# A mixture-of-experts layer with its first matmul transposed and its first weights fetched per row tile

## The diff under test

The first layer is made with the hidden index on the partitions, from weights as the stationary operand in 16 pieces of 128 x 128, so that its result after the gelu is what the second layer takes. The transposes G and their copies on VectorE go away. The first layer's weights are no longer held: SyncE reads the owner of each tile and fetches that expert's 1 MB into one of three buffers. The second layer's weights are loaded where the first layer's were. The row tiles are 39 instead of 40, the loop is written out, the output stores are issued by GpSimd, and the copy of the turned input moves from ScalarE to VectorE.

```diff
-ROW_TILES = -(-((CHOSEN * TOKENS + MOE * (P - 1)) // P) // 2) * 2
+ROW_TILES = (CHOSEN * TOKENS + MOE * (P - 1)) // P
...
-        xsT, hidden, hiddenT = st.sb("xsT", [P, KC, P]), st.sb("hidden", [P, HIDDEN]), st.sb("hiddenT", [P, FC, P])
+        xs, y, hiddenT = ([st.sb(f"{n}{i}", shape) for i in range(2)]
+                          for n, shape in (("xs", [P, DIM]), ("y", [P, DIM]), ("hiddenT", [P, FC, P])))
+        w1 = [st.sb(f"w1_{i}", [P, KC, HIDDEN]) for i in range(EXPERT_WEIGHTS)]
+        xsT = [st.sb(f"xsT{i}", [P, KC, P]) for i in range(2)]
...
+                weights = a["L1_ffn_w1"].rearrange("e (k p) f -> e p k f", p=P)
+
+                def load(j):
+                    after(sp, s_turn, j - 1)
+                    sp.dma_start(xs[j % 2][:, :], source[j]).then_inc(s_xs[j % 2], 16)
+                    e = owner(sp, j)
+                    after(sp, s_h, 2 * (j - EXPERT_WEIGHTS + 1))
+                    sp.dma_start(w1[j % EXPERT_WEIGHTS][:, :, :],
+                                 weights[bass.ds(e, 1)].rearrange("a p k f -> (a p) k f")).then_inc(
+                                     s_w1[j % EXPERT_WEIGHTS], 16)
+
+                for j in range(ROW_TILES):
+                    load(j)
...
+            def _(pool):
                 target = outs.rearrange("(t p) d -> t p d", p=P)
-
-                def one_tile(m, j):
-                    return m[j] if isinstance(j, int) else m[bass.ds(j, 1)].rearrange("a p d -> (a p) d")
-
-                def load(j, p):
-                    sp.dma_start(xs[p][:, :], one_tile(source, j)).then_inc(s_xs[p], 16)
-
-                def store(j, p):
-                    sp.dma_start(one_tile(target, j), y[p][:, :]).then_inc(s_stored[p], 16)
-
-                for j in range(2):
-                    load(j, j)
-                with sp.Fori(0, ROW_TILES // 2 - 1) as i:
-                    for p in range(2):
-                        j = 2 * i + p
-                        ahead, now, done = sp.snap(j + 2), sp.snap(j), sp.snap(j + 1)
-                        sp.wait_ge(s_turn, done)
-                        load(ahead, p)
-                        sp.wait_ge(s_y_sb, done)
-                        store(now, p)
-                for j in (ROW_TILES - 2, ROW_TILES - 1):
-                    sp.wait_ge(s_y_sb, j + 1)
-                    store(j, j % 2)
+                for j in range(ROW_TILES):
+                    pool.wait_ge(s_y_sb, j + 1)
+                    pool.dma_start(target[j], y[j % 2][:, :]).then_inc(s_stored[j % 2], 16)
...
+                def hidden(j):
+                    pe.wait_ge(s_xsT, j + 1)
+                    pe.wait_ge(s_w1[j % EXPERT_WEIGHTS], 16 * (j // EXPERT_WEIGHTS + 1))
+                    for n in range(2):
+                        after(pe, s_hiddenT, 2 * (j - 1) + n + 1)
+                        for f in range(FC // 2):
+                            at = (n * (FC // 2) + f) * P
                             for k in range(KC):
-                                mm = nc.tensor.matmul(h_ps[n][:, :], xsT[:, k, :],
-                                                      res.w1[:, bass.ds(e * KC + k, 1), n * 512:(n + 1) * 512].rearrange("p a f -> p (a f)"),
+                                mm = nc.tensor.matmul(h_ps[n][:, f * P:(f + 1) * P],
+                                                      w1[j % EXPERT_WEIGHTS][:, k, at:at + P], xsT[j % 2][:, k, :],
                                                       start=k == 0, stop=k == KC - 1)
-                            mm.then_inc(s_h, 1)
...
-                    elif what == "G":
-                        for n in range(2):
-                            pe.wait_ge(s_hidden, 2 * j + n + 1)
-                            pe.wait_ge(s_hiddenT, 2 * j)
-                            for f in range(4):
-                                at = n * 4 + f
-                                mm = nc.tensor.transpose(g_ps[n][:, f * P:(f + 1) * P],
-                                                         hidden[:, at * P:(at + 1) * P], res.ident[:])
-                            mm.then_inc(s_g, 1)
...
+                def out(j):
+                    e = owner(pe, j)
+                    pe.wait_ge(s_hiddenT, 2 * (j + 1))
+                    after(pe, s_y_sb, j - 1)
+                    for f in range(FC):
+                        mm = nc.tensor.matmul(y_ps[j % 2][:, 0:DIM], hiddenT[j % 2][:, f, :],
+                                              res.w2[:, bass.ds(e * FC + f, 1), :].rearrange("p a d -> p (a d)"),
+                                              start=f == 0, stop=f == FC - 1)
+                    mm.then_inc(s_y, 1)
+
+                pe.wait_ge(res.moe_loaded, 16)
+                for j in range(2):
+                    turned(j)
+                hidden(0)
+                for j in range(ROW_TILES):
+                    if j + 1 < ROW_TILES:
+                        hidden(j + 1)
+                    if j + 2 < ROW_TILES:
+                        turned(j + 2)
+                    out(j)
...
+                for j in range(ROW_TILES):
+                    after(act, s_y, j - 1)
+                    for n in range(2):
+                        act.wait_ge(s_h, 2 * j + n + 1)
+                        half = hiddenT[j % 2][:, n * (FC // 2):(n + 1) * (FC // 2), :]
+                        nc.scalar.activation(half.rearrange("p f q -> p (f q)"), h_ps[n][:, :],
+                                             ACT.Gelu_apprx_tanh).then_inc(s_hiddenT, 1)
...
 
-def load_experts(sp, res, a, which):
-
-    if which == 0:
-        sp.dma_start(res.w1[:], a["L1_ffn_w1"].rearrange("e (k p) f -> p (e k) f", p=P)).then_inc(res.moe_loaded, 16)
-    else:
-        sp.dma_start(res.w2[:], a["L1_ffn_w2"].rearrange("e (k p) d -> p (e k) d", p=P)).then_inc(res.moe_loaded, 16)
+def load_experts(sp, res, a):
+
+    sp.dma_start(res.w2[:], a["L1_ffn_w2"].rearrange("e (k p) d -> p (e k) d", p=P)).then_inc(res.moe_loaded, 16)
...
-        res.w1 = moe.sb("w1", [P, MOE * KC, HIDDEN])
+        res.w2 = moe.sb("w2", [P, MOE * FC, DIM])
-            cross_attention(nc, res, "x1", a["ctx_T"], cross[1], None, lambda sp: load_experts(sp, res, a, 0))
+            cross_attention(nc, res, "x1", a["ctx_T"], cross[1], None, lambda sp: load_experts(sp, res, a))
         if "e" in stages:
-            res.w2 = moe.sb("w2", [P, MOE * FC, DIM])
-            self_attention(nc, res, a, lambda sp: load_experts(sp, res, a, 1))
```

More of the change, by code:

```diff
@@ L1357, in _, with self_attention @@
                 dve.wait_ge(s_stats, TILES)
-def self_attention(nc, res, a, prefetch):
+def self_attention(nc, res, a):
     with ExitStack() as ctx:
@@ L1402, in _ @@
                 sp.dma_start(block_mask[:], a["block_mask"]).then_inc(s_mask, 16)
-                prefetch(sp)
                 sp.wait_ge(s_mask, 16)
@@ L1700, in _, with moe_experts @@
                 dve_step(nc.vector.tensor_copy(res.owner[:], owner[:]))
-MOE_ORDER = ["X1", "G0", "H1", "Y0"]
-def moe_experts(nc, res, rows, outs):
+EXPERT_WEIGHTS = 3
+def moe_experts(nc, res, a, rows, outs):
     with ExitStack() as ctx:
         st = Stage(nc, ctx, "moe")
-        xs = [st.sb(f"xs{i}", [P, DIM]) for i in range(2)]
-        y = [st.sb(f"y{i}", [P, DIM]) for i in range(2)]
-        xsT, hidden, hiddenT = st.sb("xsT", [P, KC, P]), st.sb("hidden", [P, HIDDEN]), st.sb("hiddenT", [P, FC, P])
[L1714 to L1717, removed]
-        s_xs, s_stored = ([st.sem(f"{n}{i}") for i in range(2)] for n in ("xs", "stored"))
[L1720 to L1737, removed]
@@ new lines, in moe_experts @@
+        xs, y, hiddenT = ([st.sb(f"{n}{i}", shape) for i in range(2)]
+                          for n, shape in (("xs", [P, DIM]), ("y", [P, DIM]), ("hiddenT", [P, FC, P])))
+        w1 = [st.sb(f"w1_{i}", [P, KC, HIDDEN]) for i in range(EXPERT_WEIGHTS)]
+        xsT = [st.sb(f"xsT{i}", [P, KC, P]) for i in range(2)]
+        x_ps = st.ps("x")
+        h_ps, y_ps = ([st.ps(f"{n}{i}") for i in range(2)] for n in ("h", "y"))
+        s_turn, s_xsT, s_h, s_hiddenT, s_y, s_y_sb = (st.sem(n) for n in ("turn", "xsT", "h", "hiddenT", "y", "y_sb"))
@@ L1739, in moe_experts, with owner @@
+        s_xs, s_stored = ([st.sem(f"{n}{i}") for i in range(2)] for n in ("xs", "stored"))
+        s_w1 = [st.sem(f"w1_{i}") for i in range(EXPERT_WEIGHTS)]
+        def owner(eng, j):
+            return eng.value_load(res.owner[0:1, j:j + 1], min_val=0, max_val=MOE - 1)
         with nc.Block() as block:
@@ L1767, in _ @@
+                for j in range(ROW_TILES):
+                    load(j)
+            @block.gpsimd
+            def _(pool):
+                target = outs.rearrange("(t p) d -> t p d", p=P)
+                for j in range(ROW_TILES):
+                    pool.wait_ge(s_y_sb, j + 1)
+                    pool.dma_start(target[j], y[j % 2][:, :]).then_inc(s_stored[j % 2], 16)
                 for p in range(2):
-                    sp.wait_ge(s_stored[p], 16 * (ROW_TILES // 2))
```

(49 more changed lines are left out.)

## The computation

```python
def _L1_ffn_ref(x, gate_w, w1, w2):          # w1 (8, 256, 1024), w2 (8, 1024, 256)
    gate_probs = jax.nn.softmax(jnp.einsum('bnd,de->bne', x, gate_w), axis=-1)
    top_k_probs, top_k_idx = jax.lax.top_k(gate_probs, 2)
    top_k_weights = top_k_probs / jnp.sum(top_k_probs, axis=-1, keepdims=True)
    comb = jnp.sum(jax.nn.one_hot(top_k_idx, 8) * top_k_weights[..., None], axis=2)
    h = jax.nn.gelu(jnp.einsum('bnd,edf->benf', x, w1))
    expert_out = jnp.einsum('benf,efd->bend', h, w2)
    return jnp.einsum('bne,bend->bnd', comb, expert_out)

x = x + _L1_ffn_ref(_layernorm(x, axis=-1), L1_ffn_gate_w, L1_ffn_w1, L1_ffn_w2)
```

## Baseline

| what | value |
|---|---|
| time, median of 3 runs | 2036.88 us (2034.97 to 2037.85) |
| the profiled execution | 2036.28 us, span 2034.5 us |
| TensorE busy over the span | 1754.1 us, 86% |
| first and last start of a first-layer matmul (L1786) | 1656.8 and 1973.5 us |
| last start of a second-layer matmul (L1804) | 1982.8 us |
| stretch 1672 to 1968 us: TensorE busy, granted clock, DMA | 296.00 us, 1.00, 33 GB/s |
| stretch 1590 to 1656.5 us (end of the router): TensorE busy | 3.10 us |
| stretch 1984 to 2034.5 us (combining): TensorE busy | 0.00 us |

### Its profile

One profiled execution on the slowest core, in us unless ns is written; L12 is line 12 of the kernel. 1 busy time (PEld: TensorE's weight loads), 2 busy tenths in 40 slices (PEclk: granted clock), 3 DMA queues, 4 the chain that ended last, 5 costly groups with the idle time before them and its releaser, 6 DMA issues. The chain is left out here.

```text
span 2034.5 us, 44343 instructions
## 1 busy us (share of the span) xinstructions
PE 1754.1 (86%) x16840; PEld 1236.3 (61%) x16841; DVE 1068.0 (52%) x2766; ACT 589.3 (29%) x1378; POOL 258.0 (13%) x328
## 2 busy tenths in 40 slices
PE   4999997699995499999999979999976249999990
PEld 2777765599984455555555537777755227677660
DVE  3666666466754356666666646666656302222223
ACT  2555554244431200000000025555543011111110
POOL 1101010255550000000000011101100320000005
PEclk9999999699998599999999989999987569999995
DMA  3101110500000000000000011101426110100104
GB/s 103 33 24 31 33 45 3 165 3 3 4 3 7 24 5 0 0 0 0 0 0 0 0 32 33 34 22 33 188 72 201 39 57 31 36 31 31 36 26 126
DMA packets 56368, 77.06 MB, mean 38 GB/s; under 512 B 6672, under 2 KB 40848, under 8 KB 56208
## 3 DMA queue, kind: packets, MB, share of 16 engines
q1 hardware_dynamic: 53136, 66.39, 10.4%
q0 software_dynamic: 3072, 8.39, 1.3%
HBM read 57.99 MB, written 16.78 MB: 37 GB/s over the span
## 5 line engine op out<-in xcount | busy, mean ns | idle before, releaser
L1240 PE MATMUL switch_m_ps<-switch_held_wqkv,switch_xnT 128*128 128x384 f32 x1024 | 358.7, 488 | 1.0 <-ACT switch_xnT L1280 1.0
L1240 PEld LDWEIGHTS switch_m_ps<-switch_held_wqkv,switch_xnT 128*128 128x128 f32 x1024 | 189.6, 191 | 140.0 <-issue 45.0
L1319 DVE SCALAR_TENSOR_TENSOR switch_qkv<-switch_m_ps,held_route,switch_qkv 128x384 f32<-128x384 f32 x240 | 148.2, 617 | 115.4 <-PE switch_m_ps L1240 114.8
L1786 PE MATMUL moe_h_ps<-moe_held_w,moe_xsT 128*128 x320 | 149.2, 610 | 0.8 <-ACT moe_xsT L1822 0.6
L373 PE MATMUL x_turn_ps<-res_ident,x_probs 128*128 128x128 f32 x1024 | 142.8, 275 | 4.5 <-DVE x_probsT L511 2.4
L1804 PE MATMUL moe_y_ps<-moe_held_w,moe_hiddenT 128*128 x640 | 144.8, 379 | 1.0 <-DVE moe_hiddenT L1840 1.0
L1845 DVE COPY moe_y<-moe_y_ps 128x256 f32<-128x256 f32 x40 | 17.0, 425 | 243.7 <-PE moe_y_ps L1804 243.7
L1804 PEld LDWEIGHTS moe_y_ps<-moe_held_w,moe_hiddenT 128*128 128x128 f32 x640 | 121.5, 190 | 34.4 <-issue 19.9
L1345 DVE SCALAR_TENSOR_TENSOR res_x<-switch_o_ps,held_route,res_x 128x256 f32 (+1 forms) x256 | 123.8, 484 | 34.8 <-PE switch_o_ps L1267 19.7
L373 PEld LDWEIGHTS x_turn_ps<-res_ident,x_probs 128*128 128x128 f32 x1024 | 118.0, 141 | 32.4 <-issue 19.8
L345 PE MATMUL x_stage_ps<-x_ctxT,x_weights_wk 128*128 128x512 f32 x256 | 130.8, 635 | 7.7 <-ACT x_queries L421 3.0
(11 more groups left out here) (275 smaller groups left out, 2644.7 us busy)
## 6 DMA issues: line engine op xcount, KB each, us to landing
x_ctxT<-in_ctx_T SPq DMA_DIRECT2D x32, 512.0 KB, 3.7
moe_held_w<-in_L_ffn_w SPq DMA_DIRECT2D x2, 8192.0 KB, 26.3
rows<-gate_zeros SPq DMA_DIRECT2D x1, 5120.0 KB, 16.6
moe_xs<-rows SPq DMA_DIRECT2D x40, 128.0 KB, 2.0
outs<-moe_y SPq DMA_DIRECT2D x40, 128.0 KB, 1.7
res_x<-in_x SPq DMA_DIRECT2D x2, 1024.0 KB, 6.7
switch_held_wo<-in_L_ffn_o_proj SPq DMA_DIRECT2D x1, 2048.0 KB, 17.9
out<-res_x SPq DMA_DIRECT2D x4, 512.0 KB, 3.4
```

Of the source, the lines that this page charges most:

```text
L1240: mm = nc.tensor.matmul(m_ps[e % M_BANKS][:, 0:3 * FFN_HEAD], xnT[p][:, k, :], wqkv[:, e, k, :], start=k == 0, stop=k == KC - 1)
L1319: ins = nc.vector.scalar_tensor_tensor(qkv[p][:, :], product, weight, qkv[p][:, :], ALU.mult, ALU.add)
L1786: mm = nc.tensor.matmul(h_ps[n][:, :], xsT[:, k, :], res.w1[:, bass.ds(e * KC + k, 1), n * 512:(n + 1) * 512].rearrange("p a f -> p (a f)" ...
```

## Expected

TensorE was taken to bound the experts stage. From 2036.9 us, 34 less for the tiles and 5 more at the stage's ends gave about 2008 us, range 1998 to 2021.

## On the chip

The kernel now needs 1.5% less time.

The changed kernel takes 2005.56 us (median of 4 runs, 2004.37 to 2007.53) against 2035.93 us for the kernel before on the same chip. The ratio is 0.9849, with a 95% interval of 0.9835 to 0.9862: 30.4 us less. The profiled execution of the changed kernel has a span of 2005.8 us, 28.7 us less than the one before.

The account below looks back on a forecast made before the run.

Parts of the forecast that it names:

- The transposes and the first layer: Experts stage, per tile: transposes' 0.87 us goes, first layer 3.49 becomes about 3.7 us; tile 8.03 to about 7.35 us.
- The tile left out: Experts stage: 39 row tiles instead of 40, said to give 8 of the 34 us saved.
- The stage as a whole: Experts stage on TensorE: 40 tiles of 8.03, 321 us, become 39 of 7.35, 287 us: 34 us less.
- The fetches: Experts stage, 1 MB per tile: 3.5 to 5.5 us each, hidden; only the first exposed, about 4 us more.
- The rival: Experts stage: fetches do not keep up, 9 us per tile, kernel about 2070 us; chance of slower 0.09.
- The store: End of the experts stage: the output store from GpSimd may add 1 us.
- The work ahead: Before the experts stage: the prediction gave no term for any change there.

## Afterwards

### Why the prediction was right in the main and where it was off

The main cause is TensorE's time for one row tile. The stage is bound by TensorE before and after: in the middle of it TensorE is busy for 260 of 260 us in every trace. Making the first layer transposed takes eight transposes out (0.87 us) and adds 0.08 us to the first layer, so a tile takes 7.24 us instead of 8.03. Put back alone, with the 39 tiles, the fetched weights, the written-out code and the stores from GpSimd kept, the old orientation brings the tile to 8.01 us and the kernel to 2034.34 us, 28.8 us over the changed kernel's 2005.56. That kernel, with one tile less, is still no faster than the kernel before: the 8 us of the tile left out go into a start and an end of the stage that take 2.4 and 3.7 us more, and into a later start of the stage.

Step by step:

- **The transposes and the first layer.** The forecast was 3.5 to 4.0 us for 32 passes of 128 columns, say 3.7, from passes of the same shape in the cross attention, and 7.35 us for a tile. The mechanism held; the size is 3.57 us, 0.112 us a pass, and 7.24 us. The 0.124 us that it started from was the mean of only eight passes, taken up to the start of another kind of matmul. A tile shorter by 0.11 us than the forecast 7.35 makes 4.3 us more gain over 39 tiles. The weight loads, four times as many, cost almost nothing: 8 passes of 512 columns took 3.49 us, 0.436 us each, so a quarter of the columns cost 0.26 of the time. The Trainium skill, "TensorE: Matmul & The Clock Gate", section "Back-to-back issue gap", says that the spacing in a stream of weight loads and matmuls is set by both, pipelined; the trace agrees, with 3.75 us of loads lying beside 3.73 us of matmuls.
- **The tile left out.** It was put at 8 us, one tile of the old length. With 40 tiles in the changed kernel the stage took 7.3 us more in its trace, one tile of the new length, and the kernel 5.5 in the median.
- **The stage as a whole.** The forecast was 34 us less; from the first matmul of the first layer to the last output copy it is 41.5 less. The tiles make 38.9 of it: 40 of 8.036 us less 39 of 7.245, the mean distances between the starts of first layers in the steady part. The other 2.6 lie in the first and last tiles; 1.0 of them is a wait of the old order for VectorE's copy before the last second layer, as the trace of the kernel before shows.

```profile
1979.44 3.72 PE L1804 MATMUL moe_y_ps<-moe_held_w,moe_hiddenT 128*128 x16 [1.04 <-DVE moe_hiddenT L1840]
```

- **The fetches.** That they would stay hidden but for the first was right: one landed in 5.0 us of a 7.24 us tile, and TensorE never waited in the middle. The first was put at 4 us. The way from the first input load to the first matmul of the first layer grew by 3.2, from 4.08 to 7.27; in the kernel with the old orientation put back, where TensorE waits for the fetch alone, it grew by 2.4. So the fetch costs 2.4, and the second input tile, which stands behind it in the queue and is turned first, 0.8. The rival, fetches that do not keep up, did not come: a tile of 9 us was feared and 7.24 measured.
- **The store.** This is the step that failed: the store from GpSimd was said to add perhaps 1 us at the end, and the stage's end grew by 3.7 us. With the stores issued by ScalarE instead, the gap went from 7.54 to 3.77 us and the kernel to 1999.63 us. The Trainium skill, "DMA: Bandwidth & Descriptors", section "Issuing engine by pattern", gives simple loads and stores to SyncE, and calls DMAs from SyncE and ScalarE generally faster and those from GpSimd generally more flexible. The traces agree: a store of 128 KB landed in 1.7 us (median) from ScalarE and in 2.2 us from GpSimd.
- **The work ahead.** Nothing was forecast for it, and the pair of traces shows 5.8 us more. In six traces, two of the kernel before and four of kernels with the new code, the stage starts between 1650.7 and 1658.5 us, with 7.8 us between kernels whose code ahead of it is nearly the same, so a good part can be chance. The medians still put the start 2 to 5 us later in the four than in the kernel before, by an estimate that takes the rest of each kernel as in its trace. So a steady cost was probably put at nothing; the traces locate up to 1.1 us of it, and its cause stays open.

So the total, 2008 against 2005.56, came out nearer than its parts, and that is in part luck: a gain in the stage too small by 7.5 us stood against costs too small by about the same in the traced execution (12.7, with the scatter, where 5 were forecast).

### What to carry to other kernels

Where TensorE is busy throughout, count its passes for one tile: a result made directly in the orientation that the next matmul takes saves the whole of the transposes, and here splitting a float32 matmul into four times as many passes, of 128 columns each with a weight load of its own, cost only 0.08 us in 3.5. Operands that must then be fetched per tile cost nothing here, except at the start of the stage: a fetch landed in 5.0 us, a tile took 7.24, and three buffers let fetches run ahead; slower fetches were not tried. A store that ends a stage is on the path even when all the others are hidden: look at which engine issues the last one.

### What the runs showed that was not expected

A 128 KB store issued by GpSimd landed in 2.2 us (median) against 1.7 us from SyncE, but as the last transfer of a stage it put the next stage's first gather 3.7 us later.

```profile
outs<-moe_y SPq DMA_DIRECT2D x40, 128.0 KB, 1.7
```

The store explains little of it. The last one was issued 0.3 us later after its copy than before (0.72 against 0.45 us) and landed 2.0 us after its issue instead of 1.7. From that landing to the gather 4.8 us passed, against 1.7 in the kernel before and 1.6 with the stores issued by ScalarE. So 3.1 us lie behind the landing of the store; what GpSimd does in them no row shows, and it stays open.

Behind a chain of about 1650 us the start of the experts stage lay up to 7.8 us apart in single traces of kernels with nearly the same code ahead of it, as much as one tile. A term of a few microseconds is better read from the stretch that it belongs to than from a single total.
